# Reordering the hand-over from attention to the expert blocks, and giving the last block code of its own

## What was changed

- GpSimd's two rank operations of the first ten tiles wait until VectorE has written the last mean of step 7.
- TensorE fills the wait after the last output projection with 14 small matmuls in place of 4, transposes the last chunk's rows ahead of the routing matmuls, and finishes block 0's up product before it counts the last tiles. Gate of block 1 is begun earlier, with the build of expert 0's list between its two parts; expert 1's list is built after block 1's first half of down, not before the transposes of block 2.
- VectorE multiplies block 1's gate by up before and between expert 1's marks, and takes block 2 from its buffer before it writes expert 1's list. Two `place_hot` buffers alternate.
- The last block leaves the loop: up's second half is computed in two parts with semaphores of their own, down ends per 128 tokens, the result goes through a second buffer with its own indices, and GpSimd skips one gather and the wait for the scatter before it. No rows of a following block are transposed.

The diff, cut to its core (the loops of the last expert call the new functions, and `buf` picks one of two buffers):

```diff
@@ -341,6 +345,7 @@
             e.wait_ge(S["xn_st"], 16 * early.stop // NB)
             gather(0)
             e.wait_ge(S["rank_d"], 3)
+            e.wait_ge(S["mean2_d"], NCH)
             e.tensor_tensor(ranks_before[:, early], ranks_before[:, early], ties[:, early], ALU.add).then_inc(S["rank_d"], 1)
             e.wait_ge(S["rank_d"], 4)
             e.tensor_tensor(ranks_before[:, early], ranks_before[:, early], other, ALU.mult).then_inc(S["rank_d"], 1)
...
@@ -368,10 +373,15 @@
             gather(3)
             scatter(0, first=True)
             e.wait_ge(S["starts_d"], 1)
-            n_blocks = e.value_load(starts[0:1, E:E + 1], min_val=MINB * E, max_val=MAXB * E)
-            with e.Fori(1, n_blocks) as b:
+            last_block = e.value_load(starts[0:1, E + 1:E + 2], min_val=MINB * E - 1, max_val=MAXB * E - 1)
+            with e.Fori(1, last_block) as b:
                 gather(b + AHEAD)
                 scatter(b)
+            for u in range(2):
+                e.wait_ge(S["last_y_d"], u + 1)
+                e.indirect_dma_start(out=sums[:, :], out_offset=bass.IndirectOffsetOnAxis(ap=idx_last[:, u:u + 1], axis=0),
+                                     in_=ybuf_last[:, u * D:(u + 1) * D], in_offset=None, compute_op=ALU.add,
+                                     bounds_check=TOK - 1, oob_is_err=False).then_inc(S["scattered"], 16)
 
         @block.scalar
         def _(e):
...
@@ -624,6 +634,22 @@
                 for split in splits[1]:
                     split_hi(*split)
 
+            def act_last(j):
+                take_gate_half(j, 0)
+                take_hid(j, 0, False)
+                sum_out(j)
+                take_gate_half(j, 1)
+                e.activation(idx_last[:], flat[:, bass.ds(2 * j + 2, 2)], ACT.Copy)
+                e.wait_ge(S["y_tile_ps"], j)
+                for c in range(2):
+                    e.wait_ge(S["last_hid_d"], c + 1)
+                    cols = slice(c * B, (c + 1) * B)
+                    e.activation(hhi[1][:, cols], hid[1][:, cols], ACT.Copy).then_inc(S["last_hhi_d"], 1)
+                e.wait_ge(S["wtile_d"], j + 1)
+                for u in range(2):
+                    e.wait_ge(S["last_y_ps"], u + 1)
+                    e.activation(ybuf_last[:, u * D:(u + 1) * D], pYLast[u], ACT.Copy, scale=wtile[:, u:u + 1]).then_inc(S["last_y_d"], 1)
+
             def act_pair(pr, first, more):
                 for q in range(2):
                     ei = 2 * pr + q
...
@@ -644,18 +676,16 @@
             take_gate_half(1, 0)
             take_hid(0, 1, True)
             take_gate_half(1, 1)
+            take_hid(1, 0, False)
             sum_out(1)
-            take_hid(1, 0, False)
+            take_hid(1, 1, False)
             e.wait_ge(S["u_ps1"], 2)
             take_x(2)
-            take_hid(1, 1, False)
             e.wait_ge(S["starts_d"], 1)
             act_pair(0, True, True)
             with e.Fori(1, E // 2 - 1) as pr:
                 act_pair(pr, False, True)
             act_pair(E // 2 - 1, False, False)
-            n_blocks = e.value_load(starts[0:1, E:E + 1], min_val=MINB * E, max_val=MAXB * E)
-            sum_out(n_blocks)
 
         @block.vector
         def _(e):
...
@@ -748,8 +778,8 @@
                 e.tensor_scalar(tile_i[:, :, c], slot_i[:, :, c], 7, None, ALU.arith_shift_right).then_inc(S["slot_parts_d"], 1)
 
 
-            def mark_columns(ei, t0, n):
-                e.tensor_tensor(place_hot[:, t0 * P:(t0 + n) * P].rearrange("p (t s) -> p t s", t=n),
+            def mark_columns(ei, t0, n, buf):
+                e.tensor_tensor(place_hot[buf][:, t0 * P:(t0 + n) * P].rearrange("p (t s) -> p t s", t=n),
                                 place_i[:, bass.ds(ei, 1), t0:t0 + n].rearrange("p a t -> p (a t)").unsqueeze(2).broadcast_to([P, n, P]),
                                 iota_b[:].unsqueeze(1).broadcast_to([P, n, P]), ALU.is_equal).then_inc(S["place_hot_d"], 1)
 
...
@@ -1093,12 +1123,23 @@
             e.wait_ge(S["slot_parts_d"], 4)
             mark_tiles(0)
             mark_tokens(0)
-            mark_columns(0, route_parts[1].start, route_parts[1].stop - route_parts[1].start)
+            mark_columns(0, route_parts[1].start, route_parts[1].stop - route_parts[1].start, 0)
             vec_hid(0, 0)
             write_list(0, 0)
             next_gather(2, 2, early=True)
             vec_hid(0, 1)
             vec_hid_low(0, 0)
+            vec_hid_low(0, 1)
+            mark_tiles(1)
+            e.wait_ge(S["hlo_d0"], 1)
+            vec_hid(1, 0)
+            mark_tokens(1)
+            mark_places(1, 0, 1)
+            vec_hid_low(1, 0)
+            mark_places(1, 1, 1)
+            e.wait_ge(S["hlo_d1"], 1)
+            vec_hid(1, 1)
+            take(2)
             e.wait_ge(S["slot_d"], 1)
             e.tensor_scalar(tiles_s[:], tiles_i[:], 8, None, ALU.arith_shift_right).then_inc(S["slot_d"], 1)
             e.wait_ge(S["slot_d"], 2)
...
@@ -1106,31 +1147,22 @@
             e.wait_ge(S["slot_d"], 3)
             e.tensor_tensor_scan(tile_ends[:], tiles_f[:], no_tiles[:], 0.0, ALU.add, ALU.add).then_inc(S["slot_d"], 1)
             e.wait_ge(S["slot_d"], 4)
+            e.tensor_scalar(starts[:, E + 1:E + 2], tile_ends[:, E - 1:E], -1.0, None, ALU.add)
             e.tensor_copy(starts[:, 1:E + 1], tile_ends[:]).then_inc(S["starts_d"], 1)
-            mark_tiles(1)
-            mark_tokens(1)
-            mark_places(1, 0)
-            mark_places(1, 1)
-            vec_hid_low(0, 1)
+            vec_x(2)
+            vec_hid_low(1, 1)
             e.wait_ge(S["starts_d"], 1)
             second = e.value_load(starts[0:1, 1:2], min_val=MINB, max_val=MAXB * E)
             write_list(1, second)
-            take(2)
             next_gather(3, 3)
-            vec_hid(1, 0)
-            vec_hid(1, 1)
             block_weights(0, 1, False)
             vec_weights(2)
-            vec_hid_low(1, 0)
-            vec_hid_low(1, 1)
-            vec_x(2)
+            mark_tiles(2)
+            mark_places(2, 0, 0)
+            mark_places(2, 1, 0)
+            mark_tokens(2)
             take(3)
             next_gather(4, 3)
-            mark_tiles(2)
-            mark_places(2, 0)
-            mark_places(2, 1)
-            mark_tokens(2)
-
 
             def vec_block(ei, j, first, lists, list_at=None, ahead=(), behind=(), splits=()):
                 for prepare in ahead:
...
@@ -1152,6 +1184,20 @@
                     split_lo(*split)
 
 
+            def vec_last(ei, j):
+                vec_hid(j, 0)
+                vec_hid_low(j, 0)
+                block_weights(ei, j, False)
+                e.wait_ge(S["gact_d1"], j + 1)
+                for c in range(2):
+                    e.wait_ge(S["last_up_ps"], c + 1)
+                    cols = slice(c * B, (c + 1) * B)
+                    e.tensor_tensor(hid[1][:, cols], gact[1][:, cols], pUpLast[c], ALU.mult).then_inc(S["last_hid_d"], 1)
+                for c in range(2):
+                    e.wait_ge(S["last_hhi_d"], c + 1)
+                    cols = slice(c * B, (c + 1) * B)
+                    e.tensor_tensor(hlo[1][:, cols], hid[1][:, cols], hhi[1][:, cols].bitcast(F32), ALU.subtract).then_inc(S["last_hlo_d"], 1)
+
             def vec_pair(pr, first, more):
                 for q in range(2):
                     ei = 2 * pr + q
...
@@ -1459,13 +1511,14 @@
                     e.wait_ge(S["masked_d"], NB * n + NB)
                     keep_clock(3)
                     project_out(n, pQK)
-                    keep_clock(4)
+                    keep_clock(14)
                     e.wait_ge(S["out_log_d"], n + 1)
                     turn_x2(prv)
                     turn_early(0, pEarlyX)
+                    e.wait_ge(S["x2nT_d"], prv + 1)
+                    turn_x2(n)
                     e.wait_ge(S["lists_d"], 1)
                     route(prv)
-                    turn_x2(n)
                     e.wait_ge(S["xlo_d"], 1)
                     first_hidden(pG[0], 0, 0, None, (0,))
                     route(n)
...
@@ -1474,8 +1527,8 @@
                     first_hidden(pU[0], 1, 0, "u_ps0")
                     e.wait_ge(S["x2_d"], two(n))
                     first_hidden(pG[1], 0, 1, "g_ps1")
-                    first_hidden(pU[1], 1, 1, None, (0,))
                     turn_early(1, pXT)
+                    first_hidden(pU[1], 1, 1, "u_ps1")
                     return
                 if attend and count(n):
                     turn_x()
...
@@ -1540,21 +1593,21 @@
                 pe_step(n, True, True, True)
 
             pe_step(NCH - 1, True, False, True)
-            keep_clock(2, pVY)
             count_kept(1)
-            first_hidden(pU[1], 1, 1, "u_ps1", (1,))
             e.wait_ge(S["xlo_d"], 2)
             gate_half(1, 0, 0, False)
-            build_list(0)
-            gate_half(1, 0, 1, False)
+            e.wait_ge(S["gact_d1"], 1)
+            hidden(pG[1], 0, 0, 1, None, (0,))
+            build_list(0, 0)
```

(80 more changed lines are left out.)

## The computation

```python
x = x + gla(layernorm(x))          # x: (2, 1024, 256) f32; 8 chunks of 128 tokens, 8 heads, recurrent state
h = layernorm(x)                   # 2048 tokens, D = 256
probs = softmax(h @ router_w.T)    # 8 experts
w = top_p_weights(probs, 0.9)      # keeps the most probable experts of each token up to 0.9
for e in range(8):                 # I = 512
    y = (silu(h @ gate_w[e].T) * (h @ up_w[e].T)) @ down_w[e].T
    x = x + y * w[:, e:e + 1]
```

## The kernel as it stood

| what | value |
| --- | --- |
| median of 3 runs | 404.52 us |
| profiled execution, its own time | 404.75 us |
| its span in the profile | 403.0 us |
| TensorE busy (matmul) | 376.5 us, 93% |
| VectorE, ScalarE, GpSimd busy | 274.9, 206.6, 151.9 us |
| TensorE's granted clock, mean over the span | 0.973 |
| share of the chain that ended last: TensorE | 85% |
| end of the last matmul | 390.0 us |
| TensorE waits listed from 120 us to the end: the longest | 2.9 us, for `x2n` |

### One profiled run, no edit

How to read it: one execution, slowest core, us unless ns; L and a number is a source line. 1 busy time by engine, 2 the same in 40 slices (tenths; PEclk the granted TensorE clock), 3 DMA queues, 4 the chain that set the end, 5 groups by cost and what they waited for, 6 DMA issues and landing times.

```text
span 403.0 us, 9055 instructions
## 1 busy us (share of the span) xinstructions
PE 376.5 (93%) x3218; PEld 342.3 (85%) x3219; DVE 274.9 (68%) x611; ACT 206.6 (51%) x436; POOL 151.9 (38%) x141
## 2 busy tenths in 40 slices
PE   6999999999999699699999999999999999999960
PEld 6767777777786698599999999999999999999960
DVE  3899879898798867666756856844775774654430
ACT  3765787687665423235445446544634635443430
POOL 4000000000001512375555665555665664665553
PEclk9999999999999859999999999999999999999995
DMA  5911022310410320142382382473154273332331
GB/s 163 352 54 54 2 79 77 105 53 26 171 64 7 115 48 18 42 67 48 52 223 48 55 223 48 75 202 53 28 142 120 49 211 60 59 61 49 66 64 21
DMA packets 31374, 34.79 MB, mean 86 GB/s; under 512 B 7334, under 2 KB 25456, under 8 KB 31344
## 3 DMA queue, kind: packets, MB, share of 16 engines
q0 software_dynamic: 9888, 13.39, 19.1%
q1 hardware_dynamic: 19472, 19.93, 14.8%
q10 hardware_dynamic: 1984, 1.08, 1.0%
HBM read 23.33 MB, written 11.80 MB: 87 GB/s over the span
## 4 chain that ended last, share of the span: by engine, by line
PE 85%; DVE 5%; issue 3%; ACT 2%; DMA 1%; POOL 1%; POOLq 1%; DVEq 0%; ACTq 0%
PE pS L1234 7%; PE pS L1235 6%; PE pS L1236 6%; PE pVY L1270 6%; PE pVY L1272 5%; PE pVY L1271 5%; PE pQG L1234 5%; PE pQG L1235 5%; PE pQG L1236 5%; PE pS L1322 4%; PE pVY L1183 3%; PE pQG L1188 2%; PE pX L1257 2%; PE pZ L1183 2%; PE pO L1390 2%
## 5 line engine op out<-in xcount | busy, mean ns | idle before, releaser
L363 POOL DMA_INDIRECT out_dram<-ybuf,idx_s x50 | 83.8, 1676 | 60.4 <-ACT ybuf L609 48.8
L335 POOL DMA_INDIRECT xg<-token_rows,idx_g x56 | 58.7, 1048 | 66.6 <-DVE idx_g L811 45.9
L1270 PE MATMUL pVY<-whi,hhi 128*128 128x256 f32 x200 | 59.3, 297 | 3.0 <-DVE hlo L846 3.0
L1234 PE MATMUL pS<-xhi,whi 128*128 128x256 f32 x192 | 56.8, 296 | 0.5 <-DVE xlo L821 0.5
L1272 PE MATMUL pVY<-whi,hlo 128*128 128x256 f32 x200 | 56.6, 283 | 0.0
L1271 PE MATMUL pVY<-wlo,hhi 128*128 128x256 f32 x200 | 56.6, 283 | 0.0
L1235 PE MATMUL pS<-xlo,whi 128*128 128x256 f32 x192 | 54.4, 283 | 0.0
L599 ACT ACTIVATE hhi<-masked 128x512 fp32r<-128x512 f32 x50 | 31.4, 629 | 44.7 <-DVE masked L841 44.4
L1236 PE MATMUL pS<-xhi,wlo 128*128 128x256 f32 x192 | 54.3, 283 | 0.0
L1234 PE MATMUL pQG<-xhi,whi 128*128 128x256 f32 x192 | 54.1, 282 | 0.0
L1235 PE MATMUL pQG<-xlo,whi 128*128 128x256 f32 x192 | 54.1, 282 | 0.0
(11 more groups left out here) (272 smaller groups left out, 914.7 us busy)
## 6 DMA issues: line engine op xcount, KB each, us to landing
raw<-in_L_ffn_gate_w_dram SPq DMA_DIRECT2D x8, 512.0 KB, 3.9
raw<-in_L_ffn_up_w_dram SPq DMA_DIRECT2D x8, 512.0 KB, 5.3
raw<-in_L_ffn_down_w_dram SPq DMA_DIRECT2D x8, 512.0 KB, 6.2
out_dram<-x SPq DMA_DIRECT2D x7, 256.0 KB, 2.1
token_rows<-x2n SPq DMA_DIRECT2D x7, 256.0 KB, 2.2
xs<-in_L_attn_x_dram SPq DMA_DIRECT2D x2, 768.0 KB, 5.8
token_rows<-zrow SPq DMA_DIRECT2D x7, 132.0 KB, 7.5
xg<-token_rows,idx_g POOLq DMA_INDIRECT x56
```

Of the source, the lines that this page charges most:

```text
L335: e.indirect_dma_start(out=xg[:, u, :], out_offset=None, in_=rows[:, :], in_offset=bass.IndirectOffsetOnAxis(ap=idx_g[:, u:u + 1], axis=0) ...
L363: e.indirect_dma_start(out=sums[:, :], out_offset=bass.IndirectOffsetOnAxis(ap=idx_s[:, u:u + 1], axis=0), in_=ybuf[:, u * D:(u + 1) * D], ...
L1234: e.matmul(out_c, whi[q][:, w], x_hi[:, x], start=(k == 0), stop=False)
L1270: e.matmul(y, hhi[h][:, x], whi[q][:, w], start=opens, stop=False, skip_group_check=True)
```

## Forecast, written ahead of the run

With TensorE close to gapless from about 170 to 390 us, the hand-over from attention to the blocks and the end behind the last matmul decide: 404.5 - 4.8 - 2.7 = 397.0 us, likely 393.5 to 400.5 us.

## Timing with the edit

New time over old: 0.9932, so faster.

The changed kernel takes 400.86 us (median of 20 runs, 399.95 to 407.04) against 404.53 us (20 runs, 403.53 to 404.88); the ratio is 0.9932, 95% interval 0.9912 to 0.9952. So it is faster by less than 1%: 3.7 us between the medians (2.8 us by the ratio, 404.53 x 0.0068), where 7.5 us were forecast, and the time lies above the range. The runs after the change spread more than those before: 14 of 20 lie between 399.95 and 401.45 us, at a mean granted clock near 0.988, and six between 401.95 and 407.04 us at 0.968 to 0.983 (the slow run of 407.04 us is left out of the ratio). The profiled execution took 401.95 us (span 399.8 us, clock 0.980), so its trace shows somewhat more loss than the median run has.

A forecast was written before the change was run, and what follows sets the result against it.

The forecast's parts named there:

- The end, 2.7 us: Behind the last matmul: the last gather goes and the scatter begins near 390.0 us, not 392.74 us, saving 2.7 us.
- The hand-over, 4.8 us: From attention to the expert blocks: 6 to 8 us gained at block 1, of which 4.8 us were taken to last.
- some 3 us up: Ahead of block 2's down: expert 1's list, which the third gather and first scatter follow, moves only some 3 us earlier.
- 2.4 us of slack behind the eviction: Block 2: block 1's eviction ended at 177.26 us, the transposes at 179.62 us, leaving 2.4 us of slack.
- at most 5.5 us pass block 2: At block 2's down, which needs block 1's eviction: at most about 5.5 us of the hand-over's gain gets past.
- the fall of the clock, named as a risk: At block 2's down: a wait of 3 us or more costs ten microseconds at the lower clock, 5 us.
- GpSimd's ranks later: Hand-over: with ranks held back, VectorE's negative mean takes some 0.2 us, not 1.75; TensorE's transposes start about 1.6 us earlier.
- The clock in the hand-over: From 140 to 150 us: idle shortened and filled by small matmuls, most runs at the higher clock, worth up to 4 us.

## Looking back

### Why the prediction was wrong on the hand-over and right on the end

The prediction was 397.0 us (393.5 to 400.5), as a sum of 4.8 us saved in the hand-over from attention to the expert blocks and 2.7 us at the end. The direction was right; the changed kernel takes 400.86 us against 404.53, a gain of 3.7 us in place of 7.5.

**The main cause of the small gain.** The end gave 2.4 us of the 3.7, and of what the hand-over gained almost nothing passed block 2. In the profiled executions TensorE reaches the transposes within block 2 7.2 us earlier than before (171.82 against 179.02 us), then waits 4.2 us ahead of block 2's down for the eviction of block 1, the copy of its result out of PSUM; down starts 2.7 us earlier than before (176.65 against 179.38 us). That eviction waits until the first scatter has landed; GpSimd issues that scatter behind the third gather, which needs expert 1's list; and the change builds that list later in TensorE's order, so that its start moved only 1.3 us up (163.59 against 164.93 us) and the eviction 0.7 us (175.77 against 176.44 us). In the changed kernel, in the one with 14 small matmuls put into that wait, and in the one with 4 small matmuls in place of 14 in the hand-over, the list starts up to 5.1 us apart, and block 2's down began 13.06, 13.09 and 13.15 us after it: the wait moves with the list, and the chain over GpSimd sets the distance. With the first scatter put ahead of the third gather, and nothing else, it was 11.22 us (164.22 to 175.44 us), and the kernel took 397.67 us.

**The clock behind the wait.** After the 4.2 us of idle the granted clock was 0.60 from 175 to 180 us and 0.72 to 185 us, between the levels of 1.2 and 2.4 GHz, and block 2's down to the next transposes took 11.90 us. With the clock at 1.00 the same stretch took 9.40 us in the kernel before, and 9.57 us both with the scatter put ahead and with 14 small matmuls in the wait. That is 2.3 to 2.5 us in the profiled execution, and with it 0.2 of the 7.2 us are left (188.55 against 188.78 us). The median run loses less: its mean granted clock is 0.988 and not 0.980, and with 14 small matmuls in the wait the median fell by 0.8 us only, which is not clear of nothing; how much, no trace shows.

**The end, 2.7 us: right.** With the last block's code alone the kernel took 402.14 us, 2.4 us under the 404.53 of before, and its scatter began 2.5 us earlier, with no gather ahead of it, as forecast.

**The hand-over, 4.8 us: the step that failed.** It was worth about 1.3 us (402.14 us with the last block's code alone against 400.86 us, medians; by the ratios not clear of nothing). The prediction saw the chain (list, third gather, first scatter, eviction), took the list to move "some 3 us up", added 2.4 us of slack behind the eviction, and let at most 5.5 us pass block 2. The slack was there; the other term was too large. The list moved 1.3 us, because its build was itself put behind block 1's first half of down. The third gather's indices came 1.4 us up (165.08 against 166.51 us), and 1.2 us of that were lost on GpSimd: the gather's two instructions took 1.89 and 1.16 us, the first beside VectorE's marks for expert 2, where they took 0.95 and 0.94 us before. So the landing moved 0.3 us. The eviction moved 0.7 us, because before it had not waited for the landing, as the prediction read it, but for ScalarE's copy of block 2's first half, some 0.6 us longer. With 0.7 in place of 3 us the same sum gives 3.1 us, and down did start 2.7 us earlier; the fall of the clock, named as a risk but left out of the sum, took most of that in the profiled execution. With the list built ahead of block 2's transposes again, and written sooner, the kernel took 399.32 us.

**GpSimd's ranks later: wrong sign.** TensorE was to start its transposes 1.6 us earlier. The ranks moved off the negative mean (1.75 to 0.17 us) and onto the normalisation behind it, whose two instructions took 3.16 us; the transposes started 0.9 us later.

**The clock in the hand-over: right, and the largest part.** With 14 small matmuls in the gap the clock from 140 to 150 us was 1.00 (0.54 before). With 4 of them in an otherwise unchanged kernel it was 0.58 and the time 405.38 us, 4.5 us more; up to 4 us were forecast. I had expected that block 2's wait would hide such a delay; it did not, because the list, from which the wait is counted, is built by the same engine. It also means that the new order without the ten matmuls is a loss: 405.38 us is 3.2 us more than the 402.14 us of the old hand-over with the same end. The hand-over's 1.3 us are 4.5 us from the matmuls less 3.2 us from the order. The ten matmuls in the old order, and the exchanged scatter in the old order, were not run, so what either is worth there stays open.

### What to carry to other kernels

An idle engine ahead of a wait is not slack if the chain that ends the wait starts on that engine: measure from the chain's start (here expert 1's list) to its end, and ask whether the change moves the start. Where one queue carries both prefetches and results, issue the result whose landing frees a buffer ahead of a prefetch that waits for newer data: exchanging those two lines gave 3.2 us here. Where a change puts a new order and filler matmuls in at once, measure the order without the filler. An operation that is moved off one neighbour meets the next one; look at what will run beside it.

### What the runs showed of the hardware

- VectorE's `tensor_scalar` instructions stood still beside GpSimd's elementwise operations: 1.75 us for 128x2 elements before, 0.17 us without; 3.16 us for two of 128x256, 0.73 us without. Its `scalar_tensor_tensor` with one input in PSUM took 0.41 to 0.42 us either way. The Trainium skill (SBUF — State Buffer, "Who interferes with whom") says that VectorE and GpSimd share a port pair, and that a VectorE instruction in a two-port mode and a GpSimd instruction block each other for whole instructions, and counts `tensor_scalar` among those that can enter such a mode; the trace agrees, with the numbers above, though it does not show the mode.
- The issue of an indirect gather on GpSimd took 1.81 to 1.95 us when it began while VectorE wrote its place marks (`tensor_tensor`, 128x1024 each), in seven traces, the one of the kernel before among them, and 1.44 us in the eighth; all other gathers of these traces took 0.94 to 1.22 us, but for one of 1.47 us. The Trainium skill (SBUF — State Buffer, "Who interferes with whom") reports a probe in which `tensor_tensor` did not stall such descriptor work, and says also that a VectorE instruction with two inputs in SBUF contends with a GpSimd instruction that reads SBUF. Here the issue went with up to twice the time, and the measurement decides for this operation; why, no run shows.
- Ten small matmuls more or less decided over the clock of the ten microseconds behind them (1.00 or 0.58), but not in every execution: with the same 14 it was 0.83 in one.
